# Decoder layer on one core: preparations spread over the query projection, context rounded later, and the inverse row sums of cross attention spread over partitions by DMA

## What was changed

Query projection: the loop runs over the first 20 heads, the last 12 are written out, and the preparations are placed one by one after single heads; the v_tail groups follow heads 27, 28 and 29 (numbered 0 to 31). Cross attention: the rounding of the next sequence's context moves to later places on ScalarE and GpSimd. `out_raw` and `wide_sum` go; instead the 112 x 4 inverse row sums are stored to DRAM by one DMA and read back by a second one broadcast to 128 partitions, and `divide` reads the accumulator in its own bank and the broadcast tile with a stride of four elements.

```diff
 query_projection
+        LOOP = NP - 6
 gpsimd
+            with pool.Fori(0, LOOP) as i:
+                for k in range(2):
+                    low_head(i, k)
+            for n in range(2 * (NP - LOOP)):
+                low_head(LOOP + n // 2, n % 2)
+                if n in (6, 7, 8, 9):
+                    low_ctx(2 * (n - 6))
+                    low_ctx(2 * (n - 6) + 1)
 scalar
+            for n in range(2 * (NP - LOOP)):
+                head(LOOP + n // 2, n % 2, LOOP + n // 2 < NP - 1)
+                if n < 2:
+                    tail_tokens(n)
+                elif n < 4:
+                    next_w(n - 2)
+                elif n < 8:
+                    next_ctx(n - 4)
+                elif n < 8 + TAIL_GROUPS:
+                    tail_values(n - 8)
 vector
+            for n in range(2 * (NP - LOOP)):
+                low_queries(LOOP + n // 2, n % 2)
+                if n in (3, 4):
+                    low_w(n - 3)
+                if n in (8, 9, 10):
+                    low_tail(n - 8)
+                if n in (7, 8, 9, 10):
+                    low_ctx(2 * DC + 2 * (n - 7))
+                    low_ctx(2 * DC + 2 * (n - 7) + 1)
 tensor
-            with pe.Fori(0, NP - 1) as i:
-                two_heads(i)
-            pe.wait_ge(tails_ok, 2)
-            pe.wait_ge(next_w_lo, 2)
-            for g in range(TAIL_GROUPS):
...
-            two_heads(NP - 1)
+            for n in range(2 * (NP - LOOP)):
+                head(LOOP + n // 2, n % 2)
+                if n in (7, 8, 9):
+                    tail_values(n - 7)
 cross_attention, sync
+            def widen_inverse(unit, j):
+
+                k = (j - 1) % 2
+                need(sp, rinv_ok, unit, NJ, j)
+                sp.nop().then_inc(issue, 1)
+                sp.dma_start(inv_dram[k].rearrange("(p q) -> p q", p=PAIR), rinv[:]).then_inc(inv_out, 16)
+                need(sp, inv_out, unit, 16 * NJ, 16 * j)
+                sp.nop().then_inc(issue, 1)
+                need(sp, o_ok, unit, NJ, j - 1)
+                sp.nop().then_inc(issue, 1)
+                sp.dma_start(iwide[:], inv_dram[k:k + 1].broadcast_to([P, NQ])).then_inc(inv_in, 16)
...
                     if not (first and j == 0):
+                        widen_inverse(unit, j)
                         store(unit, j)
 gpsimd
                 for j in range(NJ):
+                    if j == NJ - 1 and not last:
+                        low_ctx(unit, 3)
                     for part in range(NPART):
-                        if j == 2 and not last and part < 2:
-                            low_ctx(unit, part)
                         sums(unit, j, part)
+                        if j == 2 and not last and part == 1:
+                            low_ctx(unit, 0)
+                            low_ctx(unit, 1)
                     if j == 2 and not last:
                         low_ctx(unit, 2)
-                        low_ctx(unit, 3)
 scalar
-            def out_raw(unit, j):
...
-                    if j == NJ - 1 and ctx_next and c in (8, NCH - 1):
-                        high_ctx(unit, 2 if c == 8 else 3)
+                    if j == NJ - 1 and ctx_next and c == NCH - 1:
+                        high_ctx(unit, 2)
                 if j % 2 == 0:
                     for n in range(NV):
                         if after:
                             high_kv(unit, j, n)
-                        if n == 0 and before:
-                            out_raw(unit, j)
                         if n == 1:
-                            if j == 2 and ctx_next:
-                                high_ctx(unit, 0)
                             exponentials(unit, j, 0)
                             high_weights(unit, j, 0)
                         if n == 2:
                             exponentials(unit, j, 1)
                             high_weights(unit, j, 1)
-                            if j == 2 and ctx_next:
-                                high_ctx(unit, 1)
                         if n == 3:
                             exponentials(unit, j, 2)
                             exponentials(unit, j, 3)
+                            if j == 2 and ctx_next:
+                                high_ctx(unit, 0)
                         if n == 4:
                             high_weights(unit, j, 2)
+                        if n == 5 and j == 2 and ctx_next:
+                            high_ctx(unit, 1)
                 else:
...
-                        if n == 0 and before:
-                            out_raw(unit, j)
+                        if n == 1 and j == NJ - 1 and ctx_next:
+                            high_ctx(unit, 3)
 vector
             def divide(unit, j):
 
-                need(dve, sb_ps, unit, NJ, j)
-                need(dve, acc_out, unit, NJ, j)
+                need(dve, inv_in, unit, 16 * NJ, 16 * j)
+                need(dve, pv_ok, unit, CHUNKS, j * NCH)
                 need(dve, o_out[(j - 1) % 2], unit, 16 * NJ // 2, 16 * ((j - 1) // 2))
-                nc.vector.tensor_tensor(ost[:, (j - 1) % 2], acc[:, j % 2, 0:NQ], oraw[:], ALU.mult).then_inc(o_ok, 1)
+                k = (j - 1) % 2
+                nc.vector.tensor_tensor(ost[:, k].rearrange("d (q p) -> d q p", q=4),
+                                        acc[:, k, 0:NQ].rearrange("d (q p) -> d q p", q=4),
+                                        iwide[:].rearrange("d (p q) -> d q p", q=4), ALU.mult).then_inc(o_ok, 1)
 tensor
             def turn_sum(unit, j):
 
                 need(pe, sum_ok, unit, NJ * NMAX, j * NMAX)
-                need(pe, acc_out, unit, NJ, j - 1)
+                need(pe, o_ok, unit, NJ, j - 1)
...
-            def wide_sum(unit, j):
-                need(pe, rinv_ok, unit, NJ, j)
-                widen(acc[:, j % 2], rinv, sb_ps)
...
-                    if n == 3 and before:
-                        wide_sum(unit, j)
```

More of the change, by code:

```diff
@@ L585, in _, with low_head, low_ctx @@
             pool.nop().then_inc(q_ps, 2)
[L586 to L591, removed]
+            def low_head(i, k):
+                pool.wait_ge(w_hi, i * 2 + k + 1)
+                pool.wait_ge(q_ps, i * 2 + k + 1)
+                nc.gpsimd.tensor_tensor(wl[:, k], wr[:, k], wh[:, k].bitcast(F32), ALU.subtract).then_inc(w_lo, 1)
+            def low_ctx(n):
                 g, c = n // DC, n % DC
@@ L604, in _ @@
                 nc.scalar.activation(wh[:, k], wr[:, k], ACT.Copy).then_inc(w_hi, 1)
[L606 to L628, removed]
+            def head(i, k, more):
+                act.wait_ge(q_ps, i * 2 + k + 3)
+                act.wait_ge(stored[k], i * 32 + 32)
+                nc.scalar.activation(sh[:, k].rearrange("p (h t) -> p h t", h=2), qb[:, 2 * k:2 * k + 2, 0:HALF],
+                                     ACT.Copy, scale=SCALE2).then_inc(q_hi, 1)
+                if more:
+                    act.wait_ge(w_in[k], i * 16 + 32)
+                    nc.scalar.activation(wh[:, k], wr[:, k], ACT.Copy).then_inc(w_hi, 1)
+                act.wait_ge(q_hi, i * 2 + k + 1)
+                act.dma_start(q_dram[0, :, i * 2 + k], sh[:, k].bitcast(F32)).then_inc(stored[k], 16)
+                act.wait_ge(q_lo, i * 2 + k + 3)
+                act.dma_start(q_dram[1, :, i * 2 + k], sl[:, k].bitcast(F32)).then_inc(stored[k], 16)
@@ L629, in _, with tail_tokens @@
+            def tail_tokens(k):
+                if k == 0:
+                    act.wait_ge(x_lo, DC)
                 nc.scalar.activation(tails[k].rearrange("p c (b t) -> p c b t", t=TAIL),
-                                     x[:].bitcast(F32).rearrange("p c (b t) -> p c b t", t=T)[:, :, :, T - TAIL:T],
+                                     (xh, xl)[k][:].bitcast(F32).rearrange("p c (b t) -> p c b t", t=T)[:, :, :, T - TAIL:T],
                                      ACT.Copy).then_inc(tails_ok, 1)
-            act.wait_ge(next_w_in, 32)
@@ L633, in _, with next_w, next_ctx @@
-            for k in range(2):
+            def next_w(k):
+                if k == 0:
+                    act.wait_ge(next_w_in, 32)
                 nc.scalar.activation(split.w_hi[:, k], kv_raw[:, k], ACT.Copy).then_inc(next_w_hi, 1)
[L635 to L639, removed]
-            for g in range(TAIL_GROUPS):
-                k = g % 2
+            def next_ctx(g):
+                if g == 0:
+                    act.wait_ge(next_c_in, 16 * (NG + 1))
+                for c in range(DC):
+                    nc.scalar.activation(split.c_hi[:, c, group_cols(g)], ctx_raw(g)[:, c, 0:GW[g]], ACT.Copy).then_inc(next_c_hi, 1)
@@ L642, in _, with tail_values @@
+            def tail_values(g):
+                k, rows = g % 2, tail_rows(g)
                 act.wait_ge(t_ps, g + 1)
@@ L644, in _ @@
                     act.wait_ge(t_out[k], 32)
-                rows = tail_rows(g)
                 nc.scalar.activation(th[0:rows, k], tb[0:rows, k], ACT.Copy).then_inc(t_hi, 1)
@@ L649, in _ @@
```

(69 more changed lines are left out.)

## The computation

```python
def _L0_xattn_ref(latents, context, Wq, Wk, Wv, Wo):
    # N_HEADS 32, HEAD_DIM 128, N_KV_HEADS 4, N_GROUPS 8, q_len 56, kv_len 1556
    hidden_states = jnp.concatenate([context, latents], axis=1)
    q = (latents @ Wq).reshape(b, q_len, N_KV_HEADS, N_GROUPS, HEAD_DIM)
    k = (hidden_states @ Wk).reshape(b, kv_len, N_KV_HEADS, HEAD_DIM)
    v = (hidden_states @ Wv).reshape(b, kv_len, N_KV_HEADS, HEAD_DIM)
    scores = jnp.einsum('bqhgd,bkhd->bhgqk', q, k) / jnp.sqrt(HEAD_DIM)
    attn = jax.nn.softmax(scores.astype(jnp.float32), axis=-1)
    out = jnp.einsum('bhgqk,bkhd->bqhgd', attn, v)
    return out.reshape(b, q_len, N_HEADS * HEAD_DIM) @ Wo

x = x + attn(layernorm(x)); x = x + _L0_xattn_ref(layernorm(x), ctx, ...); x = x + ffn(layernorm(x))
```

## The kernel as it stood

| | |
|---|---|
| time, median of 3 runs | 3062.43 us (3061.52 to 3068.78) |
| the profiled execution: its own time, span | 3066.52 us, 3064.7 us |
| PE (TensorE) busy | 2892.5 us, 94% |
| PEld (weight loads) busy | 2640.4 us, 86% |
| DVE (VectorE) busy | 2160.0 us, 70% |
| ACT (ScalarE) busy | 1735.7 us, 57% |
| POOL (GpSimd) busy | 1579.0 us, 52% |
| mean granted TensorE clock, share of full speed | 0.976 |
| query projection, 420 to 460 us: PE busy, clock | 28.37 of 40 us, 0.87 |
| cross attention, 700 to 1700 us: PE, DVE, ACT, POOL busy | 976.81, 821.97, 667.62, 635.64 us |
| `out_raw` (L956), ACT | 64 times, median 539 ns |
| `divide` (L1077), DVE | 64 times, median 602 ns |

### Profiler output for the unedited kernel

The page is one execution under the profiler, slowest core; times in us unless marked ns, Lnnn a source line. Parts: engine busy times, 40 slices in busy tenths (PEclk is TensorE's granted clock), DMA queues, the critical chain, the costliest instruction groups (busy, mean ns, idle before and its releaser), DMA issues. The chain is left out here.

```text
span 3064.7 us, 53262 instructions
## 1 busy us (share of the span) xinstructions
PE 2892.5 (94%) x17066; PEld 2640.4 (86%) x17066; DVE 2160.0 (70%) x2651; ACT 1735.7 (57%) x2709; POOL 1579.0 (52%) x1163
## 2 busy tenths in 40 slices
PE   7996988999999999999999999999999999988978
PEld 6775978999999998999999999999899999976866
DVE  4552235888878888888788888888888878882334
ACT  2332334766666666666676666666666666662321
POOL 0002222657564667666575757466766656562230
PEclk9997999999999999999999999999999999998989
DMA  1015641112120212111111212021211111104521
GB/s 60 29 31 195 240 177 48 40 50 61 22 61 21 61 24 68 40 41 40 42 40 51 57 25 61 21 61 29 64 40 42 40 42 40 26 10 155 188 74 41
DMA packets 279316, 188.21 MB, mean 61 GB/s; under 512 B 217516, under 2 KB 248732, under 8 KB 277932
## 3 DMA queue, kind: packets, MB, share of 16 engines
q1 hardware_dynamic: 264096, 149.43, 17.6%
q10 hardware_dynamic: 14172, 32.51, 2.9%
q0 software_dynamic: 816, 3.19, 0.3%
HBM read 130.57 MB, written 50.86 MB: 59 GB/s over the span
## 5 line engine op out<-in xcount | busy, mean ns | idle before, releaser
L893 POOL TENSOR_TENSOR ca_keysum<-ca_keysum,ca_weights 128x448 f32<-128x448 f32 (+1 forms) x704 | 1120.6, 1592 | 59.7
L1070 DVE TENSOR_TENSOR ca_weights_lo<-ca_weights,ca_weights_hi 128x896 fp32r<-128x896 f32 x384 | 581.8, 1525 | 56.5 <-ACT ca_weights_hi L950 56.0
L932 ACT ACTIVATE ca_weights<-ca_bank 128x448 f32<-128x448 f32 (+1 forms) x832 | 443.8, 542 | 251.1 <-PE ca_bank L88 239.6
L1038 DVE TENSOR_TENSOR ca_keymax<-ca_bank,ca_keymax 128x448 f32<-128x448 f32 (+1 forms) x704 | 437.6, 622 | 72.7 <-ACT ca_weights L932 50.1
L1049 DVE TENSOR_TENSOR ca_weights<-ca_weights,ca_max_wide 128x1792 f32<-128x1792 f32 (+1 forms) x256 | 419.2, 1659 | 77.5 <-PE ca_max_wide L1217 77.5
L86 PE MATMUL ca_bank<-split_w_hi,split_ctx_hi 128*128 128x256 f32 x1536 | 443.0, 288 | 5.2 <-DVE ca_keymax L1038 3.8
L88 PE MATMUL ca_bank<-split_w_hi,split_ctx_lo 128*128 128x256 f32 x1536 | 431.1, 281 | 0.0
L87 PE MATMUL ca_bank<-split_w_lo,split_ctx_hi 128*128 128x256 f32 x1536 | 430.1, 280 | 0.0
L950 ACT ACTIVATE ca_weights_hi<-ca_weights 128x896 fp32r<-128x896 f32 x384 | 364.5, 949 | 104.5 <-PE ca_out L88 88.7
L890 POOL TENSOR_TENSOR ca_keysum<-ca_weights 128x448 f32<-128x448 f32 x64 | 74.3, 1161 | 615.6 <-ACT ca_weights L938 615.6
L86 PE MATMUL ca_bank<-split_ctx_hi,split_w_hi 128*128 128x384 f32 (+1 forms) x1024 | 356.0, 348 | 9.3 <-DMA ca_ident<-ident 9.3
(11 more groups left out here) (183 smaller groups left out, 5589.4 us busy)
## 6 DMA issues: line engine op xcount, KB each, us to landing
split_ctx_raw<-ctx SPq DMA_DIRECT2D x45, 768.0 KB, 5.8
q<-qp_q_stage_hi ACTq DMA_DIRECT2D x32, 448.0 KB, 2.5
q<-qp_q_stage_lo ACTq DMA_DIRECT2D x32, 448.0 KB, 2.6
ca_q_hi<-q SPq DMA_DIRECT2D x64, 224.0 KB, 3.4
ca_q_lo<-q SPq DMA_DIRECT2D x64, 224.0 KB, 3.7
oT<-ca_out_stage SPq DMA_DIRECT2D x64, 224.0 KB, 2.8
oe_o_raw<-oT SPq DMA_DIRECT2D x32, 448.0 KB, 3.4
split_ctx_raw<-ctx SPq DMA_DIRECT2D x15, 696.0 KB, 4.6
```

The source lines that it names most:

```text
L893: nc.gpsimd.tensor_tensor(su[0:w], su[0:w], pr[0:w, c], ALU.add).then_inc(sum_ok, 1)
L932: nc.scalar.activation(pr[0:w, c], bank[0:w, c % NBANK, 0:NQ], ACT.Copy).then_inc(s_out, 1)
L1038: nc.vector.tensor_tensor(mx[0:w], bank[0:w, c % NBANK, 0:NQ], pr[0:w, 0] if c == 1 else mx[0:w], ALU.max).then_inc(max_ok, 1)
L1070: nc.vector.tensor_tensor(ptl[:, s], pr[:, c:c + 2], pth[:, s].bitcast(F32), ALU.subtract).then_inc(lo_ok, 1)
```

## Measured

Change in run time: +0.8%.

The kernel became slower: 3089.51 us (3085.95 to 3093.89) against 3065.15 us (3061.52 to 3068.78) for the kernel before, a ratio of 1.008 with a 95% interval of 1.0063 to 1.0097. The forecast was 3010 us. The profiled execution has a span of 3088.7 us at a mean clock of 0.973.

The account below looks back on a forecast made before the run. TensorE was taken to bound cross attention, with VectorE the next limit. Savings of 26 + 26 + 12 less costs of 5, 4 and 3 gave 52 us, so 3010 us, range 2983 to 3042.

Parts of the forecast that it names:

- 26 us for the transposes: Cross attention: four widening transposes per period go, each period saving about 0.4 us of lost matmul time, 64 x 0.4 = 26 us.
- 26 for the rounding: Cross attention: with context rounding moved later and output copies gone, 26 us of TensorE's 31.9 us value waits counted as saved.
- 12 for the query projection: Query projection: the 8.4 us low-tail wait goes, with 2 us of smaller waits and 2 us of lowered clock: 12 us.
- 12 for what comes: Costs subtracted: 5 us passed on from VectorE's waits, 4 us exposed round trip at the end, 3 us from VectorE's fullness.
- TensorE bounds cross attention, so what it no longer does shortens the program one to one.: Cross attention: TensorE, busy 977 of 1000 us, is the limit; removed work or waits shorten the program nearly one to one.
- what VectorE takes back: Cross attention: VectorE's waits for the DMAs pass on 5 us, and its own fullness takes back another 3 us.
- The round trip through DRAM: Cross attention, reciprocal to division: store and load take 5 to 6 us against 5.2 us; VectorE waits 0 to 1 us.
- the exposed trip at the end of the stage: At the very end the DMA round trip is exposed, costing 4 us.
- The rival of the prediction: Cross attention: an 8 us round trip stops VectorE 3 us in each of 64 periods, near 3190 us; slower given 0.08.

## Review

### Why the prediction was wrong

**The main cause.** The change lost 24 us because TensorE's code ended up in an unlucky place, not through anything that the new code does. This is the first step of the prediction that failed: its sum (26 us for the transposes, 26 for the rounding, 12 for the query projection, less 12 for what comes) has no term for the loading of instructions at the jumps back, so it put it at nothing, and it measured 67.5 us, more than the whole forecast gain of 52. Without it the kernel takes 3022 us, inside the range of 2983 to 3042. The blocks of 16 KB in which TensorE's instructions are loaded ended three instructions behind the top of the loop over the 16 sequences. At each of the 13 jumps back, the sequencer loaded the block with the loop's top, executed two register operations and one weight load, and stopped again for the next block. From the last matmul of a pass to the first of the next it took 4.0 to 5.2 us instead of 0.9 to 1.3, and the matmuls after it ran at half the clock. The step from one period to the next across a jump grew by 5 us, and these steps together by 61.2 us. Eight instructions that do nothing, put ahead of the loop, took this away: 3021.97 instead of 3089.51 us. Instructions that do nothing in the kernel before, 210 of them to bring its block end to the same place, made that kernel 124 us slower (3188.85 us), of which 27 us is their own time and 88 us lie in the steps that cross a jump. When the next sequence's context loads were held back past the jump, the kernel still took 3085.45 us: DMA traffic was not the cause. The number of 16 KB instruction packets went with it each time: 145 before, 159 after, 146 with the eight instructions, 159 in the kernel before with the 210.

The Trainium skill, page "Runtime: NRT & Kernel Launch", section "Instruction fetch mechanics", states that instructions come in blocks of 16 KB, 256 instructions, that the next block is fetched in sequence, and that a taken branch out of the loaded window forces a fetch before execution goes on. The trace agrees: the branch takes 3.4 to 4.2 us in the kernel after, with one 16 KB packet in it. It agrees on the 256 as well: the change put a net 466 instructions in front of the loop, and 210 in the kernel before had the same effect, 256 fewer. The page calls the crossing of a block's end mostly hidden. That holds inside the loop, where in a pass with 10 packets (1322 to 1468 us) TensorE's only wait over 0.4 us that is not for another engine stands at the jump, but not just behind a jump; there the measurement decides.

**"TensorE bounds cross attention, so what it no longer does shortens the program one to one."** Right as far as it was tested. With the block end out of the way, the steps from j = 1 to 2 went from 33.84 to 33.44 us, the 0.4 us that the transposes had been priced at.

**The four transposes, 64 x 0.4 = 26 us.** Right in size: putting them back, with ScalarE's copy of the output that they need, cost 28.45 us. That is already net of what VectorE takes back, for which the prediction had another 5 and 3 us; the saving was spread unevenly, from 0.2 us in a step from j = 2 to 3 to 0.8 us in one from j = 3 to 0.

**The round trip through DRAM.** Right in its size. The prediction took 5 to 6 us for store and load against 5.2 us of room. Measured from the end of the reciprocal, the second DMA had landed after a median of 5.3 us. The issues of the kernel after:

```profile
1461.66 0.34 SPq L877 DMA_DIRECT2D inv<-ca_inv_rowsum  x1
1463.26 0.36 SPq L882 DMA_DIRECT2D ca_inv_wide<-inv  x1
```

and VectorE around them:

```profile
1461.38 0.18 DVE L1100 RECIPROCAL ca_inv_rowsum<-ca_rowsum 112x4 f32<-112x4 f32 x1
...
1466.78 0.96 DVE L1120 TENSOR_TENSOR ca_out_stage<-ca_out,ca_inv_wide 128x448 f32<-128x448 f32 x1
```

The second DMA lands a median of 3.6 us after its issue, so about when VectorE comes to the division. Over the whole span VectorE waited 7.3 us for it, and 5.1 us of that is the exposed trip at the end of the stage; the 2.2 us left stand against the 5 us of the prediction. At the end the last division comes 3.1 us later after the last row maximum, where 4 us were forecast. The rival of the prediction, an 8 us trip that stops VectorE in each period for about 3190 us, did not occur.

**The query projection, 12 us.** Right in its direction, a little small: the first row maximum of cross attention came 16.6 us earlier, and the 8.4 us wait for the low tail is gone. No run puts these preparations back alone, so the rest of the 16.6 us is not divided among its causes.

**"With the context rounding moved later, I count 26 us of the value wait as saved."** Wrong; this is the second step that failed. With the rounding back in its old places the kernel took 3019.35 us against 3021.97 us, so the term is zero within the scatter of the runs. The wait for the low values did fall, from 37.6 to 16.0 us, but a wait for the last key maximum rose from 1.4 to 22.2 us. The prediction followed ScalarE, which got free earlier, and not GpSimd, onto whose row sums two blocks of context subtractions were moved.

**What the sum should have been.** 28 (transposes and output copy, 28.7 us in the 63 steps between row maxima alone) + 17 (query projection) + 0 (rounding) - 3 (from the last row maximum to the end, 3.2 us longer) gives 42 us; 3065 - 42 = 3023 us, which is the kernel with eight instructions in front. Against this the prediction had 26 us too much for the rounding, and 10 us too little for the transposes net of what VectorE takes back, 5 for the query projection and 1 for the end, so part of its 52 us is errors that cancel. The missing term was the code's place. The kernel before had only a hint of it: TensorE stood still for 9.9 us in 13 pieces ahead of the loop's first matmul, once for each jump back, and waited for no other engine (the profile calls such a wait "issue"). So each jump already cost 1 us. A change that adds a net 466 instructions to TensorE's program ahead of the loop and takes 32 out of it moves the block ends against the loop's top; whether it would move one into the bad place could not be read from that row.

### What to carry to other kernels

When a wait named "issue", in which the engine waits for no other, stands ahead of the first instruction of a loop, once for each pass, compare the number of 16 KB instruction packets before and after an edit; if it rose by one for each pass, shift the loop by a few idle instructions before judging the edit. Time a change to a looped program at two code positions, since 8 instructions were worth 67.5 us here and the change itself 43 us. And when work is moved to a later place on one engine, look for what now stands behind it on each engine that takes part: the total of TensorE's waits, not the one that was attacked, says if anything was won.

### What the runs showed of the hardware

- A jump back in TensorE's program occupied its sequencer for 3.4 to 4.2 us in the kernel after and 3.7 to 4.1 us in the kernel before; about 3.0 us of it are covered by matmuls already handed over. A second block needed at once added 3 to 4 us that nothing covers (stops of 4.0 to 5.2 us against 0.9 to 1.3), and up to 6 us in the kernel before with 210 increments (stops of 5.7 to 7.1 us).
- Each of the 13 stops of 4.0 to 5.2 us was followed by a granted clock of 0.50, the 1.2 GHz level; after the stops of 0.6 to 1.4 us of the kernel with eight increments it stayed at 1.00. The steps from j = 3 to 0 show 5.6 us between the two (39.98 and 34.40 us), of which 3.6 are the stop itself; the rest goes with the lower clock.
- In the kernel before, the wait of 2.0 us for the low values was followed by a clock of 0.50 for about 3 us in 9 of 14 sequences. In the kernel after and the one with eight increments this wait and the new one for the key maximum last at most 1.5 us each, and behind neither did the clock fall.
- Idle semaphore increments on TensorE start 0.15 us apart: 64 of them fill 9.8 us and 210 fill 32 us. Only a part of that fitted into the wait for the identity matrix, so they moved the first row maximum by 8.6 and 27.2 us. Eight of them ended before the matrix landed and did not move it.
- VectorE's division took 0.96 us instead of 0.60 us for the same 448 elements of 128 partitions once the accumulator, the inverse sums and the output were read and written in an order in which the inverse sums have a stride of four elements. What this costs in the time was not measured alone; it is contained in the 28 us that the two DMAs gained.
